# Moving loads in a transformer layer kernel on eight cores: expert weights, output inputs, latent weights

### What is the reference?

```python
local = _local_attention(heads(q), heads(k), heads(v))
pooled = x.reshape(B, nlat, chunk, D).mean(axis=2)      # 64 latents of the whole x
rkv = pooled @ rkv_w + rkv_b
...
gate = jax.nn.sigmoid(local @ gl_w + remote_h @ gr_w)
mixed = gate * local + (1.0 - gate) * remote_h
return mixed @ out_w + out_b
...
shared_out = jax.nn.silu(sg) * su @ shared_down_w.T
topk_idx, w, _scores = _route(xf, router_w, correction_bias)    # 4 of 16 experts
g = jnp.einsum('sc,ech->esh', xf, gate_w)
u = jnp.einsum('sc,ech->esh', xf, up_w)
hw = jax.nn.silu(g) * u * combine.T[:, :, None]
routed = jnp.einsum('esh,ehc->sc', hw, down_w)
return (shared_out + routed).reshape(B, T, C)
...
x = _layernorm(x + _L0_attn_ref(x, ...), axis=-1)
x = _layernorm(x + _L0_ffn_ref(x, ...), axis=-1)
```

### What does the change do?

The latents' and the router's weights are laid out by the host so that each partition reads one contiguous row, and their two loads stand behind the last ring load. The views of experts 11 to 15 are split into four groups: experts 11 and 12 (six loads at tiles 0 to 2, the rest at tiles 3 to 8), 13 (tiles 9 to 12), 14 (tiles 13 to 24), 15 (tiles 26 to 37), waited for at tiles 11, 16, 32 and 48. An expert has at most 2,048 tokens, 16 tiles, which bounds from below the tile at which the late ones can begin. The shared down weights are loaded one 512 KB piece at a time at tiles 20 to 55. The inputs of the output tiles get twelve slots instead of four, partly over weights that no later tile needs; the first eight are loaded at tiles 67 to 78, the next four behind the last store. The gather buffers `cg` become four instead of six.

```diff
@@ -22,9 +22,9 @@
 
 INPUTS = [("x_oth", [14336, 1024]), ("x_own", [2048, 1024]),
           ("x_halo", [128, 1024]), ("qkv_w", [12, 128, 2048]),
-          ("rq_w", [128, 2048]), ("rkv_w", [1024, 512]),
+          ("rq_w", [128, 2048]), ("rkv_w", [128, 4096]),
           ("rout_w", [256, 1024]), ("out_w", [1024, 1024]),
-          ("router_wT", [1024, 16]), ("wx_in", [128, 16, 6144]),
+          ("router_wT", [128, 128]), ("wx_in", [128, 16, 6144]),
           ("gu_in", [32, 128, 1024]), ("sdw_in", [8, 128, 2048]), ("ident_in", [128, 128]),
           ("zpool_in", [128, 64]), ("rowflag_in", [128, 1]), ("rep16_in", [16, 8, 128]),
           ("glgr_in", [128, 16, 16]),
...
@@ -110,7 +110,8 @@
 NL = len(LATER)
 
 RN = 4
-NCG = 6
+NCG = 4
...
@@ -346,16 +347,17 @@
             if c == 1:
                 for nm_, _ in CONSTS_GE:
                     e.dma_start(out=t[nm_][:], in_=d[nm_ + "_in"]).then_inc(k.s_gec, 16)
-            if c == 3:
-                e.wait_ge(pr_mm, pr_base(3))
-                e.wait_ge(own_pl, 8)
-                e.dma_start(out=rkvw, in_=R3(d["rkv_w"])).then_inc(k.s_rkvw, 16)
-                e.dma_start(out=t["routerw"][:], in_=R3(d["router_wT"])).then_inc(k.s_routerw, 16)
             for j in range(0 if c == 0 else 17 * c - 9 + RN, NP if c == 3 else 17 * c + 8 + RN):
                 if j >= RN:
                     e.wait_ge(pool_mm, j - RN + 1)
                 e.dma_start(out=ring[:, j % RN], in_=R3(d["x_oth"])[:, j:j + NP + 1:NP, :]
                             ).then_inc(s_ring[j % RN], 16)
+
+        e.wait_ge(pr_mm, pr_base(3))
+        e.wait_ge(own_pl, 8)
+        e.dma_start(out=xown[:], in_=d["rkv_w"].rearrange("p (a m) -> p a m", a=4)).then_inc(k.s_rkvw, 16)
+        e.dma_start(out=t["routerw"][:].rearrange("p a b -> p (a b)"), in_=d["router_wT"]
+                    ).then_inc(k.s_routerw, 16)
 
         def keep_bf16(T):
...
-    hsr = AT("hsr", [128, 4, 16, 128], BF16, W0 + 36 * KB)
-    y1r = AT("y1r", [128, 4, 1024], F32, W0 + 52 * KB)
-    cg = [AT(f"cg{i}", [128, 4, 1024], F32, W0 + 72 * KB + 16 * KB * i) for i in range(NCG)]
+    hsr = [AT(f"hsr{i}", [128, 16, 128], BF16, W0 + (32 + 8 * i) * KB) for i in range(NSL)]
+    y1r = [AT(f"y1r{i}", [128, 1024], F32, W0 + (36 + 8 * i) * KB) for i in range(NSL)]
+    cg = [AT(f"cg{i}", [128, 4, 1024], F32, W0 + 128 * KB + 16 * KB * i) for i in range(NCG)]
...
     s_rc, s_lo, s_sdw = k.sem("rc_ld"), k.sem("lo_ld"), k.sem("sdw_ld")
     s_hst = [k.sem(f"hs_st{i}") for i in range(2)]
-    s_wx = [k.sem(f"wx_ld{i}") for i in range(5)]
-    EXPERTS = [(0, 6), (6, 8), (8, 10), (10, 11), (11, 16)]
-    FIRST = {x0: g for g, (x0, _) in enumerate(EXPERTS)}
+    s_wx = [k.sem(f"wx_ld{i}") for i in range(8)]
+    EXPERTS = [(0, 6), (6, 8), (8, 10), (10, 11), (11, 13), (13, 14), (14, 15), (15, 16)]
+    FIRST = {0: 0, 6: 1, 8: 2, 10: 3, 11: 4, 16: 5, 32: 6, 48: 7}
     s_xr = [k.sem(f"xr{i}") for i in range(3)]
     s_ys = [k.sem(f"ys{i}") for i in range(2)]
-    s_hsr = [k.sem(f"hsr{i}") for i in range(4)]
-    s_y1r = [k.sem(f"y1r{i}") for i in range(4)]
+    s_in = [k.sem(f"in_ld{i}") for i in range(NSL)]
     s_cg = [k.sem(f"cg{i}") for i in range(NCG)]
...
+
+    VIEWS_AT = {i: [] for i in range(NT)}
+    for c in range(12):
+        VIEWS_AT[c // 2 if c < 6 else c - 3].append((4, c))
+        VIEWS_AT[9 + c // 3].append((5, c))
+        VIEWS_AT[13 + c].append((6, c))
+        VIEWS_AT[26 + c].append((7, c))
+    SHARED_AT = [20, 23, 26, 36, 39, 42, 52, 55]
+    TILE_AT = [67, 69, 71, 73, 75, 76, 77, 78]
+
+    def over(T):
+
+        m = -(-(32 + 8 * (T + 1)) // 12)
+        return min(16 * m, 63 + m)
 
     def gpsimd_f(e):
...
-            e.dma_start(out=dst[:, x0:y1, 0:512], in_=src[:, x0 - 8:y1 - 8, :]).then_inc(s_wx[g], 16)
-            if x1 == 16:
+            if x0 < 15:
+                e.dma_start(out=dst[:, x0:y1, 0:512], in_=src[:, x0 - 8:y1 - 8, :]).then_inc(s_wx[g], 16)
+            else:
                 e.dma_start(out=wxs[c][:, 15 * 6144:15 * 6144 + 512], in_=src[:, 7, :]
                             ).then_inc(s_wx[g], 16)
 
         def load_shared(g):
-            for q in (2 * g, 2 * g + 1):
-                e.dma_start(out=sdw[:, 2 * q:2 * q + 2], in_=d["sdb_sp"][q, :, :, 0:1024]).then_inc(s_sdw, 16)
+            e.dma_start(out=sdw[:, 2 * g:2 * g + 2], in_=d["sdb_sp"][g, :, :, 0:1024]).then_inc(s_sdw, 16)
 
         e.dma_start(out=rc[:], in_=d["rc_in"]).then_inc(s_rc, 16)
...
@@ -1578,8 +1593,6 @@
         for s in s_hst:
             e.wait_ge(s, 16 * 4)
         e.wait_ge(k.s_sdb, 16 * 8)
-        for c in range(4):
-            load_view(4, c)
 
         def store_y(i):
             e.wait_ge(yea, i + 1)
@@ -1588,35 +1601,40 @@
                         ).then_inc(s_ys[i % 2], 16)
 
         def load_hidden(T):
-            e.dma_start(out=hsr[:, T % 4], in_=d["hs_sp"][T]).then_inc(s_hsr[T % 4], 16)
+            e.dma_start(out=hsr[T % NSL][:], in_=d["hs_sp"][T]).then_inc(s_in[T % NSL], 16)
 
         def load_y1(T):
-            e.dma_start(out=y1r[:, T % 4, :], in_=d["y1_sp"][T]).then_inc(s_y1r[T % 4], 16)
+            e.dma_start(out=y1r[T % NSL][:], in_=d["y1_sp"][T]).then_inc(s_in[T % NSL], 16)
 
         for i in range(NT):
-            if 3 <= i < 11:
-                load_view(4, i + 1)
+            for g, c in VIEWS_AT[i]:
+                load_view(g, c)
             if i >= 3:
                 store_y(i - 3)
-            if 70 <= i < 74:
-                e.wait_ge(dn_mm, 66)
-                load_shared(i - 70)
-            if 74 <= i < 78:
-                e.wait_ge(dn_mm, 69)
-                load_hidden(i - 74)
-                load_y1(i - 74)
+            if i in SHARED_AT:
+                g = SHARED_AT.index(i)
+                e.wait_ge(dn_mm, 16 * (g // 3 + 1))
+                load_shared(g)
+            if i in TILE_AT:
+                T = TILE_AT.index(i)
+                e.wait_ge(dn_mm, over(T))
+                load_hidden(T)
+                load_y1(T)
         for i in range(NT - 3, NT):
             store_y(i)
+        for T in range(len(TILE_AT), NSL):
+            e.wait_ge(dn_mm, over(T))
+            load_hidden(T)
+            load_y1(T)
         for T in range(16):
-            if T + 4 < 16:
+            if T + NSL < 16:
                 e.wait_ge(sd_mm, T + 1)
-                load_hidden(T + 4)
+                load_hidden(T + NSL)
             e.wait_ge(od, T + 1)
-            e.dma_start(out=d["out"][T * 128:(T + 1) * 128, :], in_=y1r[:, T % 4, :]
-                        ).then_inc(s_o[T % 4], 16)
-            if 1 <= T and T + 3 < 16:
+            e.dma_start(out=d["out"][T * 128:(T + 1) * 128, :], in_=y1r[T % NSL][:]).then_inc(s_o[T % 4], 16)
+            if 1 <= T and T - 1 + NSL < 16:
                 e.wait_ge(s_o[(T - 1) % 4], 16 * ((T - 1) // 4 + 1))
-                load_y1(T + 3)
+                load_y1(T - 1 + NSL)
         for s in s_o:
             e.wait_ge(s, 16 * 4)
 
@@ -1691,7 +1709,7 @@
 
         def expert_gate_up(i):
             if i in FIRST:
-                e.wait_ge(s_wx[FIRST[i]], 16 * 24 if i == 11 else 16 * 12)
+                e.wait_ge(s_wx[FIRST[i]], 16 * 12)
             if i == 0:
                 e.wait_ge(ssilu, NL)
...
         for T in range(16):
-            e.wait_ge(s_hsr[T % 4], 16 * (T // 4 + 1))
+            e.wait_ge(s_in[T % NSL], 32 * (T // NSL + 1))
             if T >= 2:
                 e.wait_ge(y2a, T - 1)
...
@@ -2017,11 +2035,11 @@
                 e.tensor_copy(out=yb[:, j % 2, 512:1024], in_=ps[3][:]).then_inc(yed, 1)
 
         for T in range(16):
-            y = y1r[:, T % 4, :]
-            e.wait_ge(s_y1r[T % 4], 16 * (T // 4 + 1))
+            y = y1r[T % NSL][:]
+            e.wait_ge(s_in[T % NSL], 32 * (T // NSL + 1))
...
-        "rkv_w": f32c(inputs["L0_attn_rkv_w"]),
+        "rkv_w": np.ascontiguousarray(
+            f32c(inputs["L0_attn_rkv_w"]).reshape(8, 128, 512).transpose(1, 0, 2).reshape(128, 4096)),
         "rout_w": f32c(inputs["L0_attn_rout_w"]),
...
         "gu_in": gu,
         "sdw_in": sdw,
```

More of the change, by code:

```diff
@@ L112 @@
 RN = 4
-NCG = 6
+NCG = 4
+NSL = 12
 def proj_units(c):
@@ L1750, in tensor_f @@
                 for c in range(16):
-                    m = e.matmul(psd[T % 2][nh][:], hsr[:, T % 4, c, :], sdw[:, c, nh * 512:(nh + 1) * 512],
+                    m = e.matmul(psd[T % 2][nh][:], hsr[T % NSL][:, c, :], sdw[:, c, nh * 512:(nh + 1) * 512],
                                  start=(c == 0), stop=(c == 15))
@@ L2019, in vector_f @@
         for T in range(16):
-            y = y1r[:, T % 4, :]
-            e.wait_ge(s_y1r[T % 4], 16 * (T // 4 + 1))
+            y = y1r[T % NSL][:]
+            e.wait_ge(s_in[T % NSL], 32 * (T // NSL + 1))
             e.wait_ge(sd_mm, T + 1)
             for nh in range(2):
-                h = y1r[:, T % 4, nh * 512:(nh + 1) * 512]
+                h = y1r[T % NSL][:, nh * 512:(nh + 1) * 512]
```

(6 more changed lines are left out.)

### What did one profiled run look like?

The page is one execution under the profiler, slowest core; times in us unless marked ns, Lnnn a source line. Parts: engine busy times, 40 slices in busy tenths (PEclk is TensorE's granted clock), DMA queues, the critical chain, the costliest instruction groups (busy, mean ns, idle before and its releaser), DMA issues. The chain is left out here.

```text
span 1353.5 us, 23039 instructions; the slowest of 8 cores (1327.5 to 1353.5 us)
## 1 busy us (share of the span) xinstructions
PE 1100.8 (81%) x6095; PEld 514.1 (38%) x6095; DVE 729.0 (54%) x1725; ACT 615.9 (46%) x1467; POOL 311.5 (23%) x338
## 2 busy tenths in 40 slices
PE   6899999968668479788769999769999996877672
PEld 2444444424323133333324444435555453332220
DVE  5047868738886654635326665223333332376677
ACT  3548686756646445655441111335555553021112
POOL 3112111201050505231221020212222221373210
PEclk9999999979668588999879999989999999898886
DMA  9979999986789477869979996696767779799995
GB/s 144 174 111 141 148 146 147 152 116 99 160 128 133 154 136 181 175 133 137 172 158 169 179 200 147 187 333 214 241 234 234 232 230 317 266 316 325 323 330 195
DMA packets 132087, 261.13 MB, mean 193 GB/s; under 512 B 11184, under 2 KB 62128, under 8 KB 131968
## 3 DMA queue, kind: packets, MB, share of 16 engines
q0 software_dynamic: 64928, 137.07, 57.7%
q1 hardware_dynamic: 67040, 122.60, 27.2%
HBM read 267.45 MB, written 91.75 MB: 265 GB/s over the span
## 5 line engine op out<-in xcount | busy, mean ns | idle before, releaser
L1751 PE MATMUL ps<-sdw,hsr 128*128 128x512 bf16 x512 | 127.0, 412 | 39.6 <-DVE y1r L2025 38.5
L1679 PE MATMUL ps<-wxs,xT 128*128 x632 | 151.8, 383 | 4.9 <-DMA wxs<-wb_sp 3.9
L974 ACT ACTIVATE p_b<-ps_sc,mn_sb 128x128 bf16<-128x128 f32 x256 | 91.8, 363 | 103.1 <-DVE mn_sb L1205 101.6
L1524 POOL DMA_INDIRECT xr<-y1b_sp,tok x79 | 74.8, 946 | 262.8 <-PE tr L1688 201.3
L2003 DVE TENSOR_TENSOR h<-sg,ps 128x256 bf16<-128x256 bf16 x79 | 33.2, 421 | 167.1 <-ACT sg L1775 167.1
L1679 PE MATMUL ps<-wxs,hT 128*128 x316 | 84.3, 391 | 27.1 <-DVE yb L2017 24.1
L2030 DVE SCALAR_TENSOR_TENSOR y1r<-cg,wk,y1r 128x1024 f32<-128x1024 f32 x64 | 82.2, 1285 | 41.3 <-DMA cg<-ys_sp,slotu 37.3
L1751 PEld LDWEIGHTS ps<-sdw,hsr 128*128 128x128 bf16 x512 | 52.5, 104 | 114.5 <-issue 65.6
L357 POOL DMA_DIRECT2D ring<-x_oth x56 | 39.4, 706 | 238.4 <-PE ps_pool L490 228.5
L381 POOL TENSOR_TENSOR xres<-xres,outbrep 128x1024 f32<-128x1024 f32 x16 | 37.6, 2351 | 223.1 <-DMA xres<-x_own 223.1
L1202 DVE COPY_PREDICATED ps_sc<-pick,ps_sc 128x256 f32<-128x256 uint32 x128 | 54.5, 425 | 62.2 <-PE ps_sc L588 61.0
(11 more groups left out here) (233 smaller groups left out, 2037.7 us busy)
## 6 DMA issues: line engine op xcount, KB each, us to landing
ys_sp<-yb SPq DMA_DIRECT2D x79, 512.0 KB, 3.3
ring<-x_oth POOLq DMA_DIRECT2D x56, 512.0 KB, 8.0
wb_sp<-wx_in POOLq DMA_DIRECT2D x16, 768.0 KB, 21.8
wxs<-wx_in POOLq DMA_DIRECT2D x12, 768.0 KB, 42.6
xres<-x_own SPq DMA_DIRECT2D x16, 512.0 KB, 12.5
y_sp<-y1f SPq DMA_DIRECT2D x16, 512.0 KB, 10.8
hsr<-hs_sp SPq DMA_DIRECT2D x16, 512.0 KB, 14.4
y1r<-y_sp SPq DMA_DIRECT2D x16, 512.0 KB, 12.0
```

The costliest lines, as they stand in the source:

```text
L974: a = e.activation(out=p_b[:, G % 2, hh * 128:(hh + 1) * 128], in_=ps_sc[G % 2][:, hh * 256 + 128:hh * 256 + 256], func=AF.Exp, bias=mn_sb ...
L1524: e.indirect_dma_start(out=xr[i % 3][:], out_offset=None, in_=d["y1b_sp"], in_offset=bass.IndirectOffsetOnAxis(ap=tok[:, i:i + 1], axis=0) ...
L1679: m = e.matmul(out, x, wxs[at // 512][:, bass.DynSlice(off, 512)], start=start, stop=stop)
L1751: m = e.matmul(psd[T % 2][nh][:], hsr[:, T % 4, c, :], sdw[:, c, nh * 512:(nh + 1) * 512], start=(c == 0), stop=(c == 15))
```

### How fast was the old version?

| what | before |
| --- | --- |
| time, median of 3 runs (us) | 1359.62 (1358.38 to 1366.2) |
| the profiled execution's own time / its span (us) | 1355.37 / 1353.5 |
| spans of the eight cores (us) | 1327.5 to 1353.5 |
| PE, DVE, ACT busy over the span | 81%, 54%, 46% |
| last load of the ring issued / latents' weights first used (us) | 316.6 / 337.7 |
| latents' weights: issued, then time to landing (us) | 261.7, 16.8 |
| router's weights: time to landing (us) | 26.0 |
| the last expert matmuls of the routed tiles end at (us) | 1163.3 |
| in the chain that ended last: `ys_sp` stores, `cg` gathers | 5%, 3% of the span |
| moved from 1090 us to the end | 76.30 MB, mean 289 GB/s |

### What was expected?

The prediction took the kernel to be bound, where the change acts, by DMA traffic badly placed in time. Gains of 12 + 11 + 23 = 46 us, less 4 given back, took 1359.6 to 1318 us, range 1300 to 1340.

### Faster or slower?

Change in run time: -3.0%.

The changed kernel took 1321.84 us (median of 4 runs, 1320.81 to 1373.97) against 1361.42 us for the kernel before, run beside it (4 runs, 1358.38 to 1366.2). The ratio is 0.9704, 95% interval [0.9665, 0.9742]: about 40 us faster. All eight cores gained; their spans are 1295.2 to 1320.5 us against 1327.5 to 1353.5.

A forecast was written before the change was run, and what follows sets the result against it.

The forecast's parts named there:

- the attention stage: Latents' and router's weights ahead of the x_oth ring load delay it; moved behind the ring, TensorE's 12.0 us wait goes.
- the first routed tiles: TensorE's waits for the output buffer (9.85 us) and late experts' weights (3.91 us): 11 of 13.8 us go.
- the end: From the last routed tiles on: shared weights leave, inputs load earlier, the last stores' stall goes; 23 us saved.
- 4 given back: Twelve tiles of inputs still meet last stores and first gathers, and gather buffers are four for six: 4 us lost.
- The forecast's way to slower: Latents' weights land late, TensorE stops 22 us; inputs hold up stores 26 us: about 1385 us; chance of slower 0.02.
- 13 us for the shared weights that leave the end: At the end, 4.2 MB of shared weights leave a stretch with full queues at 323 GB/s: 13 us saved.
- 7 for idle rate filled by earlier inputs: Inputs loaded in the end stretch's first 27 us fill 89 GB/s of idle rate, 2.4 MB: 7 us saved.
- 3 for the last stores: At the end, the stall of the last stores, which kept the expert matmuls going until 1161 us: 3 us saved.

### Why was the prediction right, and where it was not?

The prediction was 1318 us, 42 us faster: 12 from the attention stage, 11 from the first routed tiles, 23 at the end, 4 given back. Measured were 1321.84 us, 40 us faster. The main cause is as forecast, in three about equal parts: loads that stood ahead of something urgent in a queue, or came in a stretch whose queues were already full, now move elsewhere. In the mean of the cores they are 12.0 us up to the first use of the latents' weights (the two loads in the way of the ring), 14.6 us in the first twelve routed tiles (the late experts' weights), and 16.0 us from routed tile 68 to the end (the shared weights and the output tiles' inputs). 2.6 us more before tile 0 are within the scatter; 7.9 us are lost again in between.

- Attention, 12 us. The prediction blamed a 12.0 us wait of TensorE for the ring on two loads ahead of it. The size is right: with only this part added to the kernel before, the latents' weights were used 11.8 us earlier and the time fell from 1364.11 to 1348.91 us. Two readings in it were wrong. The prediction took the ring load that landed after 42.4 us to be the one that TensorE waited for. That load is one of the ring's first, issued between 30 and 45 us, where all of them took 35.0 us or more; the changed kernel has one of 41.9 us there too. Those around the wait took at most 28.1 us. And it gave the gain to the place behind the ring ("Behind the ring they are out of its way"). With contiguous rows alone, both loads still ahead of the ring, the time was 1348.26 us, the same, and the wait 3.29 us on that kernel's slowest core instead of 12.02. The rows did it; the place adds 2.6 us that are gone by tile 0. The forecast's way to slower, the latents' weights coming too late from the end of the queue, did not show: they landed after 14.1 us and nothing waited for them.
- First routed tiles, 11 us, from waits for the output buffer and for late experts' weights. Mechanism right, size low: 14.6 us. With the late experts' loads put back exactly these 14.7 us returned, and 1340.11 us in all. The prediction counted two waits, 13.8 us, and left out what stands around them: a fall of the granted clock behind each (eight matmuls took 3.57 us behind the wait for weights at a granted clock of 0.50, and take 1.89 undisturbed), and the smaller waits.
- The middle. The prediction had no term for it. Between tiles 13 and 55 the change loads 3.1 MB of late experts' and 4.2 MB of shared weights where the queues had idle time; the prediction said only that these bytes come later or leave the end, and priced that at nothing. Tiles 12 to 68 became 0.14 us longer each, 7.9 us in all. With the experts' loads back 3.1 us of this went, with the shared weights late 2.8, with four input slots instead of twelve 1.4. On one core the DMA engines' share rose from 0.71 to 0.83 there, and waits of ScalarE and VectorE for the store of `yb`, absent before, came to 10.6 us in 120. That the bytes cost this time is shown by taking them out; that they cost it through these waits is read from the trace and was not tested. A stage whose queues are 71% busy was not free to fill.
- The end, 23 us less 4. It gave 16.0 us. The sum was bytes over rate: 13 us for the shared weights that leave the end, 7 for idle rate filled by earlier inputs, 3 for the last stores. With the shared weights late again, 12.1 us came back in the last ten routed tiles and 11.7 us from tile 68 to the end, so that term is sound. The other two, with the 4 us given back, were to make 6 us; the new input slots with the shared weights still late brought 4.3. What limits the end now is something that the prediction did not count: VectorE's 8.73 us for each of the last nine output tiles, behind a first wait of 13.38 us for the gathers (idle time of 7.8 to 14.7 us by core, against 2.4 to 6.7 before). Eight input loads behind the last store share the queues with those gathers; with four slots, where they are not, the longest such wait was 4.0 to 5.0 us by core. No run moved those loads alone. What the early shared weights bring without the new slots is open: with them early and four slots the stretch took 237.8 us against 238.6 before, but that kernel keeps the change's single semaphore for a tile's two inputs, and TensorE waited 41.2 us in it for residuals that it doesn't read and did not wait for before.
- Given back, 4 us: for inputs that meet the last stores and gathers, and for two gather buffers fewer. The inputs do hold up the stores: with four slots the last ten routed tiles were 5.7 us shorter than with twelve, far from the 26 us of the forecast's way to slower. Of the buffers no price shows (with six in the kernel with four slots the output tiles took 198.7 us, with four 195.8), but both kernels have the wait for residuals, which could hide one.

So the forecast total is near the measured one partly by luck, as errors offset each other: in the mean of the cores' spans, which fell by 37.3 us, 3.6 us too little in the first tiles and 2.6 us not foreseen before tile 0 stand against 7.9 us of unpriced middle and 3 us too much at the end.

### What carries over to other kernels?

When a load holds up a queue, look at the length of its rows before moving it: here the 32 KB load with 64-byte rows, the 1 MB one with 2 KB rows, or both had to be laid out anew, and where they stood then hardly mattered. Loads needed late can go where the queues are idle, but that has a price per tile (0.14 us of 3.36 here at 83% busy instead of 71%), so put it into the sum. When one part of a change is put back to find its worth, look whether the waits are put back too: with twelve slots no wait shows for the semaphore shared by a tile's two loads, with four TensorE waited 20 to 51 us by core for a load that it doesn't read, and the run no longer told what the part was worth.

### What was not expected of the hardware?

One load, 32 KB as written and read in 1,024 rows of 64 bytes, took 26.0 us to land, longer than the 16.8 us of the 1 MB load ahead of it; in 512-byte rows it took 16.8 us at the same place. As the ring loads behind it drained, the DMA share of the core fell to 0.1 to 0.2 for some 4 us and the rate to 25 to 27 GB/s, with TensorE still waiting for a ring load for the first 2 of them: a few of the 16 engines were late and the others idle. Which of the two loads kept them late is open, and so is why only these few were late.
